# Reordering loads, weight folds and projections in a fused wavelet, gated-recurrence and feed-forward kernel

## Chip, cores and metric

The kernel runs on one core of a Trainium2 chip. The metric is device time in microseconds (us) of one execution. The core's engines work in parallel from their own instruction streams and meet by semaphores: TensorE (PE) multiplies matrices, VectorE (DVE) does elementwise work, reductions and scans, ScalarE (ACT) does activations and copies, GpSimd (POOL) does elementwise work, SyncE (SP) issues DMA transfers, as ACT can too. All tensors are float32 except the quantised feed-forward operands.

## What is computed

The input is 8 images of 256 x 256. They go through a gated three-level Haar transform, then a gated linear recurrence (as in Mamba), then a feed-forward layer quantised per tensor, with residuals around the last two. Cut to what matters here:

```python
# token stage: three levels of Haar analysis, then gates and synthesis
for _ in range(3):
    cur, h, v, d = _dwt2(cur); details.append((h, v, d))
aw  = sigmoid(cur.reshape(B, -1) @ Wa + ba);  rec = cur * aw
for (h, v, d), (Wd, bd) in zip(reversed(details), det_params):
    w = softmax(stack([h, v, d], 1).reshape(B, -1) @ Wd + bd)
    rec = _idwt2(rec, h * w[0], v * w[1], d * w[2])

# recurrence stage, on layernorm(rec)
x_proj, z = split(x @ W_in.T);  x_conv = silu(causal_conv4(x_proj) + conv_b)
Bm, Cm, dt_in = split(x_conv @ W_x.T)              # 16, 16, 512 columns
alpha = sigmoid(0.1 * softplus(dt_in @ W_dt.T + b_dt))
gated = (1 - alpha) * sigmoid(mean(Bm)) * x_conv
h = scan(h * clip(alpha, .01, .99) + gated)        # along the tokens
y = (h * sigmoid(mean(Cm)) + D * x_conv) * silu(z);  out = y @ W_out.T
# then the feed-forward stage on the layernorm of the sum
```

## The kernel before

**Tiling.** The images form two sets of four; each set has 1024 tokens and lies on 128 partitions (32 per image, eight rows of 256 each). The recurrence stage works on four groups (g = 0 to 3) of 512 tokens, that is two images; groups 0 and 1 are set 0, groups 2 and 3 set 1. The 512 inner channels are four tiles (m = 0 to 3) of 128.

**Order of the work.** It is written out by hand, one stream for each engine; each engine executes its stream strictly in order. DVE does the wavelet analysis of both sets (`analyse`), then the dots of set 0 with the gate weights Wa, wd1, wd2, wd3 (`dot`, L875), which wait for those weights. Here wd1, wd2, wd3 are the program's names for levels of 32, 64 and 128 columns, with 36, 144 and 576 KB for each image's copy, four copies each. PE sums the partial dots over partitions (`gate_logits`, L397). Then come gates, synthesis, statistics and `norm(0)` (L955), the dots of set 1 (L1064 to L1067), and the convolutions.

**Folding.** W_dt and W_x are multiplied once by PE into one matrix `fold` (`fold_weights`, L377, four calls of eight fp32 matmul passes into banks 0 to 3; ACT copies each with `take_fold`, L758). `fold_means` (L388) does the same for the two mean rows into bank DZ[0]; ACT copies them to `gw` at L763.

**Turning.** `turn` (L408) transposes half a set of normalised slots on PE, `take_turned` (L646) copies it into `xnT` on ACT. Two of the eight slots of a set are normalised by ACT (`norm_back`, L628), the others by DVE.

**A group.** `project(0, g, m)` (L421) makes channel tile m of x_proj in bank X0 or X0+1 in turn, so tile n waits until the convolution of tile n-2 has ended (`conv_done`). `last_tap` on ACT (L655) writes the first tap, `convolve` on DVE (L977) adds the other three. `silu_x` (L671) makes x_conv from two tiles at a time. `gate_rows(g)` and `time_step(g, m)` (L431) multiply it by `gw` and `fold`; `gate_sigmoid` (L688), `soft_plus` (L663) and `decay` (L695, L696) on ACT follow, then POOL's `gate_inputs` (L334), DVE's `recur` (L989 to L1001) and POOL's `gate_outputs` (L346). `project(1, g, m)` makes z in the DZ banks, `silu_z` (L678) reads it.

**Order inside group(0) on PE before:** tiles 0 and 1 of group 1, gate_rows(0), time step 0, tile 2 of group 1, time step 1, tile 3 of group 1, time steps 2 and 3, z tiles 2 and 3. ACT's `group` follows the same order; `silu_x(1)` comes after the decays of group 0.

**Queues.** SP issues the images, half of wd3, params, W_x, W_dt, the state rows of W_x (`wbc`), W_in and the later weights. ACT issues Wa, wd1, wd2 and the other half of wd3 ahead of its first computing instruction. Later SP spreads the gate rows (L266, L270), and POOL, which issues no DMA, does gate_inputs(0), the merge of the last synthesis of set 1 (L305, L307), deviations(1) (L322) and gate_inputs(1) in this order.

Of the kernel before, what the change touches and what calls it, by code (L numbers as in the profile page):

```python
# [41 lines left out]
def build(nc, x, wa, wd3, wd2, wd1, w_in_t, w_x, w_dt_t, w_out_t, w1_t, w2_t, params, b2_rep, out):  # L42
# [8 lines left out]
    with ctx:  # L51
# [187 lines left out]
        def _(sp):  # L239
# [3 lines left out]
            sp.dma_start(img[:, 3072:4096], x[1, :, 1024:2048]).then_inc(x_loaded1b, 16)  # L243
            for b in (0, 1):
                load_detail(sp, 0, wd3, b)
            sp.dma_start(par[:, :], params[:, :]).then_inc(par_loaded, 16)
# [3 lines left out]
                         w_dt_t.rearrange("(m p) n -> p m n", p=P)).then_inc(wx_loaded, 16)  # L250
            for c in range(2):
                sp.dma_start(wbc[:, c * INNER:(c + 1) * INNER],
                             w_x[c * STATE:(c + 1) * STATE, :]).then_inc(wbc_loaded, 16)
            sp.dma_start(winT[:, :].rearrange("p (k n) -> p k n", k=KT),
                         w_in_t.rearrange("(k p) n -> p k n", p=P)).then_inc(win_loaded, 16)
# [116 lines left out]
        def _(pe):  # L372
# [80 lines left out]
            def group(g):  # L453

                nxt = g + 1 < GROUPS
                same_set = nxt and g % GPS == 0
                if nxt and g != GPS - 1:
                    project(0, g + 1, 0)
                    project(0, g + 1, 1)
                gate_rows(g)  # L460
                time_step(g, 0)
                if same_set:
                    project(0, g + 1, 2)
                time_step(g, 1)
                if same_set:
                    project(0, g + 1, 3)
                if g == GPS - 1:
                    turn(g + 1, (X0, X0 + 1))
                    pe.wait_ge(gate_ready, g + 1)
                    turn(g + 2, (OB, GB))  # L470
                time_step(g, 2)
                time_step(g, 3)
                if g == 0:
                    project(1, g, 2)
                    project(1, g, 3)
                elif g == GPS - 1:
                    project(1, g, 0)
                    pe.wait_ge(xnT_ready, 8)
                    project(0, g + 1, 0)
                    project(0, g + 1, 1)  # L480
                    project(1, g, 1)
                    project(0, g + 1, 2)
                    project(0, g + 1, 3)
                    project(1, g, 2)
                    project(1, g, 3)
                elif nxt:
                    for m in range(MT):
                        project(1, g, m)
# [16 lines left out]
            for it in range(MT):  # L505
                fold_weights(it)
            fold_means()
# [3 lines left out]
            turn(1, (2, 5))  # L511
            pe.wait_ge(win_loaded, 16)
            pe.wait_ge(xnT_ready, 4)
            project(0, 0, 0)
            project(0, 0, 1)
            gate_logits(2, 0, 4)
# [89 lines left out]
        def _(act):  # L606
# [91 lines left out]
            def group(g):  # L698
# [6 lines left out]
                gate_sigmoid(g)  # L705
                nc.scalar.preload_act_table_set("softplus")
                soft_plus(g, 0)
                if same_set:
# [7 lines left out]
                if same_set:  # L716
# [16 lines left out]
                if nxt:  # L733
# [10 lines left out]
            for l, src in ((2, wd1), (1, wd2)):  # L744
                for b in range(IMG):
                    load_detail(act, l, src, b)
# [13 lines left out]
            for it in range(MT):  # L760
                take_fold(it)
            act.wait_ge(fold_summed, MT + 1)
            A(gw[:, :], bank(DZ[0])[:, 0:P * MT], ACT.Copy).then_inc(fold_ready, 1)  # L763
            norm_back(0)
            take_turned(0, (0, 1))
            take_turned(1, (2, 5))
            last_tap(0, 0)
            last_tap(0, 1)
            gate_functions(2, 0, 4)
# [444 lines left out]
```

## Time and profile before

| | |
|---|---|
| median of 3 runs | 300.88 us (298.38 to 301.58) |
| profiled execution | 301.1 us, its span 299.1 us |
| mean granted TensorE clock | 0.937 of full speed |
| busy: PE, DVE, ACT, POOL | 225.9, 247.7, 136.2, 79.2 us |
| transfers | 15.54 MB, 11.20 MB of it read from HBM |

The span runs from the first to the last instruction of the profile; the time of an execution has 2.0 us around it here. Busy time is an average over very different stages. The views used below are the page (busy time, transfers), the chain of waits (what released what, back from the end), the timeline (each engine's instructions in order, with the idle time before them and what ended it) and windows (busy time and granted clock in a stretch). L431 is line 431 of the kernel.

### The profile page before, as it was taken

The page shows a single profiled execution, that of the slowest core. Times are in us where ns is not written, and L with a number is a line of the kernel's source. Part 1 is how long each engine was busy: PE and PEld are TensorE (multiplying, and loading weights), DVE is VectorE, ACT ScalarE, POOL GpSimd, SP SyncE. Part 2 cuts the span into 40 slices and gives each one's busy share as a digit, 9 for nine tenths or more (in the row PEclk, how much of TensorE's full clock was granted, in tenths as well). Part 3 has the DMA queues.
Part 4 walks back from the last instruction along what each step waited for, and adds up shares of the span by engine and source line. Part 5 has one row for each costly group of instructions (what it writes and reads, how often), then busy time and mean ns, then how long its engine had stood idle before and what let it go on. Part 6 is the DMA issues. An engine that isn't in the chain of part 4 may idle for free.

```text
span 299.1 us, 2386 instructions
## 1 busy us (share of the span) xinstructions
PE 225.9 (76%) x734; PEld 120.0 (40%) x736; DVE 247.7 (83%) x475; ACT 136.2 (46%) x146; POOL 79.2 (26%) x65
## 2 busy tenths in 40 slices
PE   0000199778999959998899999999739956962975
PEld 0000134533444324543344465464628832411653
DVE  5983999959936699989999999908996787998995
ACT  0100011534651665776362492256238046995950
POOL 0000002000024632940038014640451110003992
PEclk9999999959999979999999999999977995995699
DMA  7999900000030014010010010110000000000133
GB/s 236 238 265 272 347 1 0 0 0 3 0 70 0 0 27 150 2 24 11 0 35 0 1 35 2 44 27 0 1 0 2 0 1 0 0 2 0 38 123 122
DMA packets 8220, 15.54 MB, mean 52 GB/s; under 512 B 1520, under 2 KB 3824, under 8 KB 8208
## 3 DMA queue, kind: packets, MB, share of 16 engines
q1 hardware_dynamic: 6896, 13.46, 15.3%
q10 hardware_dynamic: 1312, 1.93, 2.8%
q8 instruction: 6, 0.10, 0.1%
q14 instruction: 6, 0.05, 0.1%
HBM read 11.20 MB, written 2.10 MB: 44 GB/s over the span
## 4 chain that ended last, share of the span: by engine, by line
PE 50%; DVE 23%; ACT 7%; DMA 7%; issue 6%; POOL 2%; ACTq 2%; POOLq 1%; DVEq 0%
PE ps L431 24%; PE ps L421 9%; PE ps L449 7%; DMA wave<-in_wd 7%; PE ps L377 6%; DVE small L1150 5%; DVE arena L977 4%; POOL img L316 2%; ACTq L234 2%; DVE img L1165 2%; PE ps L584 1%; DVE lh L875 1%; ACT arena L695 1%; DVE arena L993 1%; ACT L720 1%
## 5 line engine op out<-in xcount | busy, mean ns | idle before, releaser
L421 PE MATMUL ps<-xnT,winT 128*128 128x512 f32 x128 | 60.8, 621 | 5.7 <-DVE arena L977 2.9
L431 PE MATMUL ps<-arena,fold 128*128 128x512 f32 x128 | 56.4, 592 | 0.0
L977 DVE SCALAR_TENSOR_TENSOR arena<-ps,par,arena 128x510 f32<-128x510 f32 (+2 forms) x48 | 35.3, 745 | 13.7 <-ACT arena L655 12.5
L421 PEld LDWEIGHTS ps<-xnT,winT 128*128 128x128 f32 x128 | 24.8, 198 | 38.6 <-issue 31.5
L346 POOL TENSOR_TENSOR wave<-arena 128x512 f32<-128x512 f32 x16 | 22.9, 1434 | 55.5 <-DVE arena L1001 35.5
L334 POOL TENSOR_TENSOR arena<-arena,gates 128x512 f32<-128x512 f32 x16 | 23.1, 1469 | 51.6 <-DMA gates<-gate_row 35.4
L431 PEld LDWEIGHTS ps<-arena,fold 128*128 128x128 f32 x128 | 24.2, 190 | 30.1 <-issue 30.1
L449 PE MATMUL ps<-woutT,wave 128*128 128x256 f32 x128 | 31.3, 407 | 5.3 <-DVE small L1029 5.3
L449 PEld LDWEIGHTS ps<-woutT,wave 128*128 128x128 f32 x128 | 26.1, 206 | 10.1 <-issue 6.2
L397 PE MATMUL ps<-small,ones_blk 128*128 128x9 f32 (+2 forms) x6 | 1.4, 313 | 35.9 <-DVE lh L875 35.9
L322 POOL TENSOR_TENSOR small<-small 128x4 f32<-128x4 f32 x8 | 8.7, 1084 | 66.2 <-DVE small L944 66.2
L663 ACT ACTIVATE arena<-ps,par 128x512 f32<-128x512 f32 x16 | 11.0, 687 | 32.4 <-PE ps L431 32.4
L993 DVE TENSOR_TENSOR_SCAN arena<-arena 128x256 f32<-128x256 f32 x32 | 24.0, 801 | 0.4
L598 PE MATMUL ps<-w2q,wave 128*128 128x256 bf16 x128 | 18.0, 303 | 5.1 <-DVE wave L1173 5.1
L1150 DVE TENSOR_REDUCE small<-arena 128x1 f32<-128x1024 f32 (+1 forms) x17 | 18.4, 1147 | 2.1 <-ACT arena L795 2.1
L655 ACT ACTIVATE arena<-ps,par 128x512 f32<-128x512 f32 x16 | 12.3, 776 | 16.9 <-PE ps L421 16.9
L989 DVE SCALAR_TENSOR_TENSOR arena<-arena 128x512 f32<-128x512 f32 (+1 forms) x13 | 12.6, 972 | 8.5 <-ACT arena L696 8.5
L584 PE MATMUL ps<-wave,w1q 128*128 128x512 bf16 x62 | 17.0, 430 | 3.3 <-DVE wave L1147 3.1
L431 PE MATMUL ps<-arena,gw 128*128 128x512 f32 x32 | 16.0, 646 | 4.2 <-ACT arena L671 4.2
L795 ACT ACTIVATE arena<-ps,small 128x1024 f32<-128x1024 f32 (+1 forms) x17 | 18.1, 1179 | 2.1 <-PE ps L584 2.1
L316 POOL TENSOR_TENSOR img<-img,b2s 128x256 f32<-128x256 f32 x16 | 18.1, 1166 | 0.1
L598 PEld LDWEIGHTS ps<-w2q,wave 128*128 128x128 bf16 x128 | 13.2, 108 | 9.8 <-issue 6.3
(113 smaller groups left out, 334.7 us busy)
## 6 DMA issues: line engine op xcount, KB each, us to landing
img<-in_x SPq DMA_DIRECT2D x4, 512.0 KB, 5.7
gates<-gate_row SPq DMA_DIRECT2D x16, 128.0 KB, 2.3
out<-img SPq DMA_DIRECT2D x7, 256.0 KB, 2.1
wave<-in_wd SPq DMA_DIRECT2D x2, 576.0 KB, 12.0
wave<-in_wd ACTq DMA_DIRECT2D x2, 576.0 KB, 19.0
arena<-in_w_x SPq DMA_DIRECT2D x1, 1024.0 KB, 20.9
arena<-in_w_dt_t SPq DMA_DIRECT2D x1, 1024.0 KB, 26.2
winT<-in_w_in_t SPq DMA_DIRECT2D x1, 1024.0 KB, 22.9
```

What stands on the lines that cost most here:

```text
L316: pool.tensor_tensor(out=h, in0=h, in1=b2s[:, :], op=ADD).then_inc(b2_added, 1)
L334: pool.tensor_tensor(out=rec[g % 2][:, cm], in0=xcv[g % 2][:, cm], in1=gate, op=MUL)\
L346: pool.tensor_tensor(out=yo, in0=rec[g % 2][:, cm].rearrange("p (b g r) -> p b g r", b=2, r=ROWS), in1=silz[:, cm].rearrange("p (b g r) -> ...
L421: last = nc.tensor.matmul(bank(X0 + m % 2 if part == 0 else DZ[m]), lhsT=winT[:, c:c + P], rhs=xnT[:, k * NTOK + g * GRP:k * NTOK + (g + 1 ...
L431: last = nc.tensor.matmul(out, lhsT=w[:, k * stride + at:k * stride + at + P], rhs=xcv[g % 2][:, k * GRP:(k + 1) * GRP], start=k == 0, sto ...
L449: return nc.tensor.matmul(bank(b)[:, 0:SIDE], lhsT=y[n // ROWS][:, at:at + P], rhs=woutT[:, m * SIDE:(m + 1) * SIDE], start=m == 0, stop=m ...
L584: last = nc.tensor.matmul(bank(2 * pair + t // BANK % 2), lhsT=w1q[:, k * HID + m * P:k * HID + (m + 1) * P], rhs=xq[:, k * NTOK + t:k * N ...
L598: last = nc.tensor.matmul(bank(2 + t % 6)[:, 0:SIDE], lhsT=hidq[:, k * NTOK + t * P:k * NTOK + (t + 1) * P], rhs=w2q[:, k * SIDE:(k + 1) * ...
L795: A(hid[:, m * NTOK + at:m * NTOK + at + size], ps[:, b:b + size], ACT.Gelu, scale=s_1, bias=b1s[:, m:m + 1]).then_inc(gelu_done, 1)
L977: ins = V.scalar_tensor_tensor(dst[:, :, j:], src[:, :, 0:SIDE - j], w, dst[:, :, j:], MUL, ADD)
L993: a = step(V.tensor_tensor_scan(st[:, ci], alpha[:, ci], st[:, ci], 0.0, MUL, ADD))
L1150: st = step(V.tensor_reduce(amax_h[:, n:n + 1], hid[:, m * NTOK + at:m * NTOK + at + size], AX.X, MAX, apply_absolute_value=True))
```

## The change

Three things change, all before the second set enters the recurrence.

1. Loads: the four transfers of wd2 move from ACT's queue to SP's, behind the images. On SP, params and the half of wd3 follow, then W_x, W_dt, W_in and only then the state rows of W_x.
2. The fourth `fold_weights` moves behind both turnings of set 0 on PE, and its copy behind `take_turned` on ACT. `fold_means` moves behind the first two projections, its copy behind their taps.
3. In group 0, `project(0, 1, 2)` and `project(0, 1, 3)` run ahead of the time steps of group 0, directly behind gate_rows(0). On ACT their taps and all of `silu_x(1)` run behind gate_sigmoid(0), ahead of the softplus table load. Group 2, which has the same code, keeps its order.

No instruction is added or dropped.

```diff
         @block.sync
             sp.dma_start(img[:, 3072:4096], x[1, :, 1024:2048]).then_inc(x_loaded1b, 16)
+            for b in range(IMG):
+                load_detail(sp, 1, wd2, b)
+            sp.dma_start(par[:, :], params[:, :]).then_inc(par_loaded, 16)
             for b in (0, 1):
                 load_detail(sp, 0, wd3, b)
-            sp.dma_start(par[:, :], params[:, :]).then_inc(par_loaded, 16)
...
+            sp.dma_start(winT[:, :].rearrange("p (k n) -> p k n", k=KT),
+                         w_in_t.rearrange("(k p) n -> p k n", p=P)).then_inc(win_loaded, 16)
             for c in range(2):
                 sp.dma_start(wbc[:, c * INNER:(c + 1) * INNER],
                              w_x[c * STATE:(c + 1) * STATE, :]).then_inc(wbc_loaded, 16)
-            sp.dma_start(winT[:, :].rearrange("p (k n) -> p k n", k=KT),
-                         w_in_t.rearrange("(k p) n -> p k n", p=P)).then_inc(win_loaded, 16)
         @block.tensor, group(g)
                 gate_rows(g)
+                if g == 0:
+                    project(0, g + 1, 2)
+                    project(0, g + 1, 3)
                 time_step(g, 0)
-                if same_set:
+                if same_set and g:
                     project(0, g + 1, 2)
                 time_step(g, 1)
-                if same_set:
+                if same_set and g:
                     project(0, g + 1, 3)
         @block.tensor, start
-            for it in range(MT):
+            for it in range(3):
                 fold_weights(it)
-            fold_means()
             pe.wait_ge(fold_ready, 2)
             turn(0, (0, 1))
             pe.wait_ge(fold_ready, 3)
             turn(1, (2, 5))
+            fold_weights(3)
             pe.wait_ge(win_loaded, 16)
             pe.wait_ge(xnT_ready, 4)
             project(0, 0, 0)
             project(0, 0, 1)
+            fold_means()
             gate_logits(2, 0, 4)
         @block.scalar, group(g)
                 gate_sigmoid(g)
+                if g == 0:
+                    last_tap(g + 1, 2)
+                    last_tap(g + 1, 3)
+                    silu_x(g + 1)
                 nc.scalar.preload_act_table_set("softplus")
                 soft_plus(g, 0)
-                if same_set:
+                if same_set and g:
                     last_tap(g + 1, 2)
...
-                if same_set:
+                if same_set and g:
                     last_tap(g + 1, 3)
...
-                if nxt:
+                if nxt and g:
                     silu_x(g + 1)
         @block.scalar, start
-            for l, src in ((2, wd1), (1, wd2)):
-                for b in range(IMG):
-                    load_detail(act, l, src, b)
+            for b in range(IMG):
+                load_detail(act, 2, wd1, b)
             for b in (2, 3):
                 load_detail(act, 0, wd3, b)
...
-            for it in range(MT):
+            for it in range(3):
                 take_fold(it)
-            act.wait_ge(fold_summed, MT + 1)
-            A(gw[:, :], bank(DZ[0])[:, 0:P * MT], ACT.Copy).then_inc(fold_ready, 1)
             norm_back(0)
             take_turned(0, (0, 1))
             take_turned(1, (2, 5))
+            take_fold(3)
             last_tap(0, 0)
             last_tap(0, 1)
+            act.wait_ge(fold_summed, MT + 1)
+            A(gw[:, :], bank(DZ[0])[:, 0:P * MT], ACT.Copy).then_inc(fold_ready, 1)
             gate_functions(2, 0, 4)
```

## Rows read from the trace of the kernel before

**Rows 1.** The page, part 1: busy us, share of the span and instructions by engine.

```profile
PE 225.9 (76%) x734; PEld 120.0 (40%) x736; DVE 247.7 (83%) x475; ACT 136.2 (46%) x146; POOL 79.2 (26%) x65
```

**Rows 2.** The chain of waits: start us, us, what held it.

```profile
7.92 20.47 DMA wave<-in_wd
...
37.05 16.89 PE ps L377 x32
...
57.53 3.84 ACT xnT L646 x4
...
71.17 8.85 PE ps L421 x20
...
103.81 1.15 ACT arena L696
```

**Rows 3.** Timeline of PE, 104 to 116 us: start, us, engine, line, operation [idle before].

```profile
108.24 5.20 PE L431 MATMUL ps<-arena,gw 128*128 128x512 f32 x8 [4.18 <-ACT arena L671]
```

**Rows 4.** Timeline of DVE, the dots of the first set.

```profile
21.46 0.67 DVE L875 SCALAR_TENSOR_TENSOR lh<-wave 128x384 bf16<-128x384 f32 x1 [1.05 <-DMA wave<-in_wd]
...
28.41 2.19 DVE L875 SCALAR_TENSOR_TENSOR lh<-wave 128x1536 bf16<-128x1536 f32 x1 [5.11 <-DMA wave<-in_wd]
```

**Rows 5.** Timeline of all engines, first normalisation to first convolution.

```profile
51.07 1.38 DVE L955 TENSOR_SCALAR lh<-img,small 128x256 f32<-128x256 f32 x4
...
55.85 1.09 PE L408 MATMUL ps<-ident,lh 128*128 128x128 f32 x8
...
65.29 0.78 ACT L655 ACTIVATE arena<-ps,par 128x512 f32<-128x512 f32 x1 [3.93 <-PE ps L421]
...
66.10 2.31 DVE L977 SCALAR_TENSOR_TENSOR arena<-ps,par,arena 128x510 f32<-128x510 f32 x3 [3.66 <-ACT arena L655]
```

**Rows 6.** Windows: length, PE, PEld, DVE, ACT, POOL busy, granted clock, DMA, GB/s.

```profile
61.00:66.00 5.00, 4.50 (x6) 1.95 (x7) 1.44 (x12) 1.07 (x2) 0.00 (x0) 0.50 0.00 0
80.00:104.00 24.00, 24.00 (x57) 10.31 (x55) 14.32 (x19) 10.21 (x13) 8.83 (x6) 1.00 0.10 22
...
108.20:113.20 5.00, 4.96 (x8) 2.26 (x9) 4.79 (x16) 1.75 (x2) 1.22 (x1) 0.69 0.39 113
242.00:244.00 2.00, 1.80 (x15) 1.62 (x16) 2.00 (x5) 1.09 (x2) 0.00 (x0) 1.00 0.00 0
```

**Rows 7.** Windows of the loading, same columns.

```profile
0.00:21.40 21.40, 0.00 (x0) 0.00 (x0) 16.39 (x54) 1.28 (x1) 0.70 (x6) 1.00 0.94 248
21.40:31.20 9.80, 0.57 (x2) 0.50 (x2) 4.56 (x13) 0.00 (x0) 0.00 (x0) 1.00 1.03 272
```

**Rows 8.** Timeline of ACT's queue, its gate weight issues.

```profile
2.74 5.69 ACTq L234 DMA_DIRECT2D wave<-in_wd  x10
```

**Rows 9.** The page, part 6: issues, KB each, us from issue to landing.

```profile
wave<-in_wd SPq DMA_DIRECT2D x2, 576.0 KB, 12.0
wave<-in_wd ACTq DMA_DIRECT2D x2, 576.0 KB, 19.0
...
arena<-in_w_dt_t SPq DMA_DIRECT2D x1, 1024.0 KB, 26.2
```

**Rows 10.** Timeline of DVE, 80 to 111 us.

```profile
80.25 4.53 DVE L977 SCALAR_TENSOR_TENSOR arena<-ps,par,arena 128x510 f32<-128x510 f32 x6
...
89.46 2.31 DVE L977 SCALAR_TENSOR_TENSOR arena<-ps,par,arena 128x510 f32<-128x510 f32 x3 [4.68 <-ACT arena L655]
...
96.84 0.48 DVE L919 TENSOR_SCALAR wave<-wave,small 128x512 f32<-128x512 f32 x1
...
110.95 1.22 DVE L989 SCALAR_TENSOR_TENSOR arena<-arena 128x1024 f32<-128x1024 f32 x1
```

**Rows 11.** Timeline of DVE, 119 to 140 us.

```profile
119.79 1.38 DVE L990 TENSOR_SCALAR arena<-arena 128x512 f32<-128x512 f32 x1
...
133.96 4.53 DVE L977 SCALAR_TENSOR_TENSOR arena<-ps,par,arena 128x510 f32<-128x510 f32 x6 [1.34 <-ACT arena L655]
...
139.12 0.43 DVE L990 TENSOR_SCALAR arena<-arena 128x512 f32<-128x512 f32 x1
```

## The prediction

> **What bounds the kernel now.** I read the page first: DVE is busy 83% of the span and PE 76% [rows 1]. Neither engine is a roof by itself, and they take turns at setting the time, so what a change is worth has to be read from the places where the chain of waits leaves a dense engine. I therefore read the chain next [rows 2]. Up to 147 us it runs as follows. A gate-weight transfer issued by ACT holds it for 20.47 us, to 28.4. Then come the dots of the first image set on DVE, and from 37.05 the four folds of the step weights on PE, 16.89 us without a break. PE carries it again from 71.17. Near 104 PE runs out of work and the chain crosses to ACT, whose first decay ends at 104.96 and whose Silu of the second group follows the second one; PE goes on at 108.24 after 4.18 us of idle [rows 3]. Everything that the change moves lies before 105 us.
>
> The third view is the timeline around each of these places. On DVE, the dots wait twice for gate weights, 1.05 us for wd2 and 5.11 us for wd3 [rows 4]. After its first normalisation DVE does the dots of the second set, which end at 62.44 (66.10 less the idle before it), and then stands for 3.66 us until the first convolution has its tap [rows 5]. In the windows, PE is busy for all of 80 to 104 (57 matmuls in 24.00 us, 0.42 us each), and comes back at a mean granted clock of 0.69, eight matmuls in 5.0 us where eight at 0.42 take 3.4 [rows 6]. Those are three stalls, and the change has one edit for each.
>
> **Edit 1, gate weights first on two queues.** The 16 DMA engines are nearly always busy (share 0.94) and move 248 GB/s up to 21.4 us, 272 from there to 31.2 [rows 7]. Before, ACT issues four wa, four wd1, four wd2 and two wd3 transfers, while SP already sends W_x and W_dt behind its half of wd3. Bytes that now stand ahead of W_x: images 2.10 MB, wd3 4 x 576 KB = 2.36, wd2 0.59, wd1 0.15, wa 0.02, params 0.02, together 5.23 MB. Up to 21.4 us the queues moved 21.4 x 248 = 5.31 MB, so with nothing else between them the last of wd3 is in at about 21.1 us. The dots of wd1 end at 20.4 (21.46 less its idle) and those of wd2, now without that wait, at 22.3 (28.41 - 5.11 - 1.05) [rows 4]. Both waits go: 6.16 us, and I take all of it, since 21.1 leaves 1.2 us. The bound from below: ACT's last transfer took 20.5 us from its issue at 7.92 [rows 2]. With four issues fewer ahead of it, out of ten that took 5.69 us from 2.74 [rows 8], it is issued at about 5.8; if it takes 20.5 us all the same it lands at 26.3 and only 2.1 us of the 6.16 come. I stand near the upper end because the transfer shared the engines with SP's W_x, which now waits behind.
>
> Does the fold get its weights? W_dt landed 26.2 us after its issue early in SP's queue, at about 31 [rows 9]. Now 5.23 + 2.10 = 7.33 MB must be in: 5.31 by 21.4, and the other 2.02 at 272 GB/s in 7.4 us, so at about 28.8. The first fold can start behind the last gate dot, at 37.05 - 6.16 = 30.9. W_in, now ahead of the state rows of W_x, is wanted at 52 and the state rows at 56. SP's extra four issues cost SP alone, which has nothing else to do before the first gates at 75.
>
> **Edit 2, fourth fold and means behind the turnings.** The folds end at 53.94 [rows 2] and the means take 1.9 more, so the first turning runs at 55.85, though its input (four normalised slots on DVE) is ready at 52.45 [rows 5]. ACT too does the fourth fold's copy and the means' copy before its half of the normalisation. In the old time three folds would end at 53.94 - 3.4 = 50.5 (a fold is eight matmuls, 3.4 us, once past the slow first ones), in the new one, everything 6.2 earlier, at 44.3. The slots are ready at 46.3, so PE waits 2.0 us; that is also the slack W_dt has. Turning 1.1 us, turning again at 47.9 when ACT's two slots are done, 1.1 us; ACT's four copies take 3.84 us [rows 2] and end at 51.6, 61.4 before. Meanwhile PE does the fourth fold, 48.9 to 52.4, then the first projection to 54.1; ACT's tap (0.78 [rows 5]) follows, and it is there at 55.0. DVE ends the second set's dots at 62.44 - 6.16 = 56.3. So DVE finds its tap waiting and loses its whole idle of 3.66 us; the bound from below is in the rivals. The means move behind the second projection, 55.8 to 57.9, and the second set's logits behind them to 58.1; DVE wants those logits after its first convolution (2.31 us), at 58.6. They are hidden by 0.5 us. DVE's next steps (the other three convolutions) keep their lengths and are its own pace. PE, which hangs on them for its banks, starts its contiguous stretch 6.16 + 3.66 = 9.8 us earlier, at 61.4 in place of 71.17.
>
> **Edit 3, projections 2 and 3 of group 1 ahead of the time steps.** PE's work is the same: two projections of 1.7 us change places with time steps of 3.4. They add a wait. Both need conv_done 5 and 6, the first two convolutions of group 1, and the time steps of group 0 are queued behind them on PE, the softplus behind the new Silu on ACT. In the new time gate_rows ends at 73.6, since 28 matmuls of 0.43 lie between it and 61.4; DVE does those two convolutions at 80.25 - 9.8 = 70.45 for 4.53 [rows 10], so they end at 72.7 and 75.0. PE wants them at 73.6 and 75.3: no wait, by 0.9 and 0.3 us. The last two convolutions follow their taps at 76.2 and end at about 80.7. Silu of group 1, which follows the last of them, is done by about 82 and the table load behind it at about 83. The first softplus then starts some 2.6 us after its time step (73.6 + 3.4 for the two projections + 3.4 = 80.5), but nobody waits: the DZ banks are wanted again at 91 at the earliest, and the later three come at PE's pace, 3.4 apart. So PE runs through from 61.4 past 94.3 (108.24 - 4.18 - 9.8), where it used to stop: gate_rows of group 1 needs both Silu halves, ready since 82. The 4.18 us of idle and the 1.6 us of low clock behind it go [rows 3, 6]: 5.8 us.
>
> What is late next? DVE's front of the second set. The last synthesis moves from 96.84 to 80.7, and with it POOL's merge, the statistics and the normalisation behind it. The first recursion started 14.1 us after that synthesis, at 110.95 [rows 10], and could now start at 94.8; the first decay, 104.96 - 9.8 [rows 2], releases it at 95.2. PE turns the second set three products of 3.4 us after 94.3, at 104.6, with its input ready by 95, and the recursions end at 117 where the tap of group 2, for which DVE stood 1.34 us, comes at 133.96 - 15.6 = 118.4 [rows 11]. POOL's gate product (about 78 to 83) now lies under that synthesis. A clip on DVE that takes 0.43 (at 139.12) took 1.38 with POOL at work (at 119.79) [rows 11]: 1 us more. Two to four such cost 2 to 4 us on DVE, of which 1.3 are covered by that last gap. I take nothing and keep up to 2.5 us.
>
> **Sum.** 6.16 + 3.66 + 4.18 + 1.6 = 15.6 us, all carried by PE, and from 129 us on all engines keep their relative order. The profiled execution took 301.1 us (span 299.1 plus 2.0 around it), the median is 300.88: 285.5 by the one, 285.3 by the other.
>
> **A rule that speaks against it.** After fold three PE has only 2.2 us of turnings between 44.3 and 48.9. Before, two turnings next to each other at 242 to 244 ran at a granted clock of 1.00, but from 61 to 66 us, after turnings with gaps, the clock was at its lower level, 0.50 [rows 6]. The Trainium skill ("TensorE: Matmul & The Clock Gate", Part 4: PE-mode transpose) says that transposes do not count as PE-busy in the way matmuls do. By that rule the fourth fold would be more likely to meet the lower clock; the row at 242 to 244 only shows that a short stretch of them does not lower it.
>
> **Rivals.**
> A. The clock falls in the turnings. For it: the row at 61 to 66. Against it: a fold now follows them at once, where PE stood still before. At 0.50 the fourth fold takes 6.8 us instead of 3.4; 1.3 is covered, so 2.1 us are lost, with the first projection at 0.50 too 3.8. Time 287.4 to 289.1, say 288. This is also what the page's rule would give.
> B. ACT's wd3 stays slow. The bound above, 4.0 us less gain, 289.3. For it: wd3 took 19.0 us to land on ACT's queue, 12.0 on SP's [rows 9]. Against it: the byte count.
> C. DVE becomes the releaser at the set crossing, by POOL under the last synthesis: up to 2.5 us, 286.5 to 288. For it: the 1.38; against it: the two gaps that cover.
> D. Slower: the new in-order wait. PE's two projections wait for convolutions 5 and 6 with the time steps behind them. From 0.3 us of lateness of DVE on, every us costs PE one. To lose all 15.6 and 3 more, DVE would have to be 19 us late against PE; its longest stand there is 4.68 us [rows 10], the wait for a tap that the edit itself brings forward. 304 or more.
> E. No change: wd3 is not earlier and W_in or W_dt holds the fold back. W_dt would have to land at about 49 to use up the 2 us of slack and the 15.6. 301.
>
> **How the numbers follow.** Chances: forecast (283.5 to 286.9) 0.62, A 0.13, B 0.12, C 0.07, D 0.03, E 0.03. The likeliest is 285.3. Below it lies only the scatter: the three runs before spread 3.2 us, so 283.3. Above, the range must take in A, B and C: 289.5. A measurement of this kernel tells about 1%, 3 us, from no change; all cases but D and E are beyond it: faster 0.94, same 0.03, slower 0.03.
>
> **What would show it.** Right: no wait of the dots for a gate weight; the last first-set dot at 30.3; first fold near 30.9; PE idle about 2 us ahead of the first turning; DVE with no stand of over 1 us between dots and first convolution; PE unbroken from about 61 to 113; group 1's gate_rows at 94 at full clock. Wrong: a wd wait left over (B), matmuls of 0.85 in the fourth fold (A), PE waiting for DVE's convolutions 5 and 6 (D), DVE's convolution of group 2 later than its tap (C).

## The result and the profile after

The changed kernel takes 288.06 us (median of 4 runs, 287.89 to 288.79), the one before 300.09 in the same comparison (298.38 to 301.58). The ratio is 0.9665, 95% interval 0.9625 to 0.9705: faster by about 3.4%. The forecast was 285.3, 15.6 us below before; the median lies 2.8 above it and inside the range. The ratio on the 300.88 shown ahead of the forecast would give 290.8, which is outside: the kernel before scatters by 3 us, and the two ways of saying it differ by that much.

The profiled execution took 287.92 us, its span 286.0, against 301.1 and 299.1. Of the 13.1 us in the span, 11.7 come at the edits: four projection matmuls of the second image set, the last in that stretch that wait for DVE and the same in both kernels, start on PE at 135.17 where they started at 146.86. At 210 us the difference is still 11.7 (209.99 for 221.68). The other 1.4 come behind that, in stretches of low clock whose length differs between runs of kernels that are the same there: the 64 matmuls from 210 on took 16.86 us before and 16.13 after, and 15.85 to 17.02 in five of the kernels below. I don't count them to the change. So the question is the 3.9 us between 15.6 and 11.7.

All lines of the kernel have moved by a few: the projection is L423, the time step's product L433, the fold L379, the means L390, the turning L410, the logits L399, the dot L885, the convolution L987, the tap L661. The page, part 1, and the chain of waits (start, us, what held it):

```profile
PE 220.8 (77%) x734; PEld 118.5 (41%) x736; DVE 249.3 (87%) x475; ACT 136.5 (48%) x146; POOL 79.9 (28%) x65
```

```profile
5.95 18.98 DMA wave<-in_wd
...
50.43 1.94 PE ps L410 x8
52.37 4.19 PE ps L379 x8
56.56 3.43 PE ps L423 x8
60.00 1.98 PE ps L390 x16
65.18 8.85 PE ps L423 x20
74.03 3.43 PE ps L433 x8
77.47 3.43 PE ps L423 x8
80.90 13.75 PE ps L433 x32
95.38 1.28 ACT L730
97.82 1.15 ACT arena L702
103.16 1.84 DVE arena L1003 x3
...
135.17 1.98 PE ps L423 x4
```

PE is busy for 5 us less (225.9 in [rows 1]) with the same 734 matmuls: that is low clock that is gone, not work. A transfer of gate weights still stands at the head of the chain, as in [rows 2]. PE's contiguous stretch starts at 65.18 in place of 71.17, 6.0 us earlier and not 9.8. At 94.65 the chain crosses to ACT as it did before (L730 is the table load, L702 a decay), but it does not come back to PE at the second group's gates, where PE now runs without a break: DVE takes it up at 99.85 and holds it through the recursions (L1003) and the convolutions of group 2 until 135.17.

**The first edit** is read on DVE's timeline, where [rows 4] had two waits:

```profile
21.37 0.66 DVE L885 SCALAR_TENSOR_TENSOR lh<-wave 128x384 bf16<-128x384 f32 x1
...
24.95 2.19 DVE L885 SCALAR_TENSOR_TENSOR lh<-wave 128x1536 bf16<-128x1536 f32 x1 [2.91 <-DMA wave<-in_wd]
```

The wait for wd2 is gone, of the 5.11 us for wd3 2.91 are left. The page's part 6 (KB each, us from issue to landing) says which queue was the later one: no longer ACT's, as in [rows 9], but SP's.

```profile
wave<-in_wd ACTq DMA_DIRECT2D x2, 576.0 KB, 13.4
wave<-in_wd SPq DMA_DIRECT2D x2, 576.0 KB, 16.1
```

**The second edit** is read on PE's timeline and on DVE's:

```profile
33.00 0.59 PE L399 MATMUL ps<-small,ones_blk 128*128 128x3 f32 x2 [10.24 <-DVE lh L885]
33.45 12.16 PE L379 MATMUL ps<-arena 128*128 128x512 f32 x24
49.11 1.06 PE L410 MATMUL ps<-ident,lh 128*128 128x128 f32 x8 [3.51 <-DVE lh L965]
50.43 1.94 PE L410 MATMUL ps<-ident,lh 128*128 128x128 f32 x8 [0.25 <-issue]
52.16 4.40 PE L379 MATMUL ps<-arena 128*128 128x512 f32 x8
```

```profile
59.13 2.31 DVE L987 SCALAR_TENSOR_TENSOR arena<-ps,par,arena 128x510 f32<-128x510 f32 x3
62.33 0.17 DVE L897 TENSOR_TENSOR small<-ps,par 128x12 f32<-128x12 f32 x1 [0.89 <-PE ps L399]
```

DVE's stand of 3.66 us ahead of its first convolution [rows 5] is down to 0.14 (the dots end at 58.99). A new one of 0.89 us has come behind that convolution: the second set's logits, which I had hidden by 0.5 us, are late. PE stands for 3.5 us ahead of the turnings, the second turning takes 1.94 us where the first takes 1.06, and the fold behind it 4.19.

**The third edit** is read in the windows (length; PE, PEld, DVE, ACT, POOL busy; granted clock; DMA share; GB/s), here with the others of this section:

```profile
14.90:21.40 6.50, 0.00 (x0) 0.00 (x0) 6.33 (x23) 0.00 (x0) 0.00 (x0) 1.00 1.03 214
...
50.40:53.80 3.40, 3.37 (x10) 2.44 (x11) 3.40 (x3) 3.29 (x4) 0.00 (x0) 0.50 0.00 0
98.00:104.00 6.00, 6.00 (x16) 2.65 (x15) 5.83 (x17) 5.86 (x7) 1.22 (x1) 1.00 0.51 152
```

The second group's gate products start at 97.90 without any idle time ahead of them and run at the full clock, where [rows 3] had 4.18 us of idle and [rows 6] a clock of 0.69.

### The profile page after: what moved, and what is told of

Same layout as the page of the kernel before. It is cut to its first block, busy times and chain, and to the rows that moved or that the text cites. A ratio compares the mean times of both kernels' runs of the same rounds, so it can differ in the third digit from the quotient of the medians.

```text
span 286.0 us, 2386 instructions
## 1 busy us (share of the span) xinstructions
PE 220.8 (77%) x734; PEld 118.5 (41%) x736; DVE 249.3 (87%) x475; ACT 136.5 (48%) x146; POOL 79.9 (28%) x65
## 3 DMA queue, kind: packets, MB, share of 16 engines
q10 hardware_dynamic: 864, 1.34, 2.3%
## 4 chain that ended last, share of the span: by engine, by line
PE 43%; DVE 37%; issue 7%; DMA 7%; ACT 4%; SPq 2%; DVEq 0%; ACTq 0%
PE ps L433 18%; PE ps L423 10%; PE ps L451 7%; DMA wave<-in_wd 7%; DVE small L1160 6%; DVE arena L987 4%; DVE arena L1003 3%; DVE arena L1008 2%; DVE arena L999 2%; DVE arena L1000 2%; DVE arena L1011 2%; PE ps L604 2%; DVE wave L1183 2%; DVE img L1175 2%; PE ps L410 2%
## 5 line engine op out<-in xcount | busy, mean ns | idle before, releaser
L423 PE MATMUL ps<-xnT,winT 128*128 128x512 f32 x128 | 57.8, 597 | 3.0 <-DVE arena L987 3.0
L433 PE MATMUL ps<-arena,fold 128*128 128x512 f32 x128 | 56.1, 592 | 0.0
L348 POOL TENSOR_TENSOR wave<-arena 128x512 f32<-128x512 f32 x16 | 22.9, 1430 | 54.8 <-DVE arena L1011 35.5
L423 PEld LDWEIGHTS ps<-xnT,winT 128*128 128x128 f32 x128 | 23.8, 190 | 34.5 <-issue 26.8
L987 DVE SCALAR_TENSOR_TENSOR arena<-ps,par,arena 128x510 f32<-128x510 f32 (+2 forms) x48 | 35.1, 744 | 2.6 <-ACT arena L661 1.3
L433 PEld LDWEIGHTS ps<-arena,fold 128*128 128x128 f32 x128 | 24.2, 190 | 30.1 <-issue 30.1
L451 PE MATMUL ps<-woutT,wave 128*128 128x256 f32 x128 | 30.5, 400 | 5.3 <-DVE small L1039 5.3
L399 PE MATMUL ps<-small,ones_blk 128*128 128x9 f32 (+2 forms) x6 | 1.5, 330 | 32.4 <-DVE lh L885 32.4
L1003 DVE TENSOR_TENSOR_SCAN arena<-arena 128x256 f32<-128x256 f32 x32 | 24.0, 800 | 0.4
L661 ACT ACTIVATE arena<-ps,par 128x512 f32<-128x512 f32 x16 | 12.3, 776 | 12.7 <-PE ps L423 12.7
L379 PE MATMUL ps<-arena 128*128 128x512 f32 x32 | 16.6, 676 | 0.0
## 6 DMA issues: line engine op xcount, KB each, us to landing
wave<-in_wd ACTq DMA_DIRECT2D x2, 576.0 KB, 13.4
```

The costliest lines, as they stand in the source:

```text
L348: pool.tensor_tensor(out=yo, in0=rec[g % 2][:, cm].rearrange("p (b g r) -> p b g r", b=2, r=ROWS), in1=silz[:, cm].rearrange("p (b g r) -> ...
L423: last = nc.tensor.matmul(bank(X0 + m % 2 if part == 0 else DZ[m]), lhsT=winT[:, c:c + P], rhs=xnT[:, k * NTOK + g * GRP:k * NTOK + (g + 1 ...
L433: last = nc.tensor.matmul(out, lhsT=w[:, k * stride + at:k * stride + at + P], rhs=xcv[g % 2][:, k * GRP:(k + 1) * GRP], start=k == 0, sto ...
L451: return nc.tensor.matmul(bank(b)[:, 0:SIDE], lhsT=y[n // ROWS][:, at:at + P], rhs=woutT[:, m * SIDE:(m + 1) * SIDE], start=m == 0, stop=m ...
L987: ins = V.scalar_tensor_tensor(dst[:, :, j:], src[:, :, 0:SIDE - j], w, dst[:, :, j:], MUL, ADD)
L1003: a = step(V.tensor_tensor_scan(st[:, ci], alpha[:, ci], st[:, ci], 0.0, MUL, ADD))
```

## The experiments

The theories at the start: (1) the 2.7 us missing at the first edit are a matter of how fast wd3's transfers can move, or else of W_x beside them or of ACT's queue; (2) the 1.1 missing at the second are low clock in the turnings and the late logits, or else the order as such; (3) the third edit gives all that it was costed at. Each kernel is the changed one with the edit shown. Kernels that are set against the same time of the kernel before ran on one chip with it; between groups only the ratios are compared.

### The three parts one by one

Before took 299.22 us here (13 runs, 296.43 to 302.42).

**The first edit alone** (the second and third undone).

> The kernel before with the new load order alone (edit 1). Theory, terms add up: the dots wait 2.9 us for wd3 instead of 6.2 in two waits, so everything behind moves 3.5 us earlier and nothing else changes: the fold, the stand of the tap (3.66 us) and PE's idle of 4.2 us ahead of the second group's gate rows all stay; about 297.5 against 301. Rival, the load gain is taken back later because the set's first turning is bound by something else than the dots: within 1 us of the kernel before.

296.04 us, ratio 0.9922 (0.9879 to 0.9966). The wait for wd3 is 3.33 us. DVE's stand for the tap is still there, with 1.64 us, and PE has its 4.18 us of idle ahead of the second group's gates, now at 103.51. In its trace PE is 4.7 us ahead there, and its span is 4.4 us shorter; the ratio says 2.3 us (1.0 to 3.6). The trace of before against which all this is read took 301.1 us, near the upper end of its 13 runs here.

**Without the first edit** (only the two queues' orders as before).

> The changed kernel with the old load order (edits 2 and 3 without 1). Theory, terms add up: 3.5 us more than the changed kernel, about 291.5, wd waits of 1.05 and 5.1 us back, DVE without a stand of over 1 us before its first convolution, no PE idle before the second group's gate rows. Rival, the wait that PE has ahead of the first turning (3.5 us in the changed kernel) hides part of the loads: the loss is under 2 us.

291.6 us, ratio 0.976 (0.9681 to 0.9838). Both waits are back (1.61 and 4.72 us), and PE's stretch starts at 69.30, 4.1 us later than with the edit. The logits' stand is 0.89 and the second turning 1.92 here too: both belong to the second edit.

**Without the second edit.**

```diff
-            for it in range(3):
+            for it in range(MT):
                 fold_weights(it)
+            fold_means()
             turn(0, (0, 1)); turn(1, (2, 5))
-            fold_weights(3)
```

> The changed kernel with the old fold order (edits 1 and 3 without 2). Theory: what edit 2 brings is the 3.5 us stand of the tap less the 0.9 us in which DVE waits for the second set's logits, 2.6 us: about 290.5, with a stand of DVE of about 3.6 us back. Rival: edit 2 brings nothing because the clock falls in the turnings in both orders and its cost is the same or more: within 1 us of the changed kernel.

290.5 us, ratio 0.9722 (0.9653 to 0.9791). PE's timeline:

```profile
53.77 1.06 PE L410 MATMUL ps<-ident,lh 128*128 128x128 f32 x8 [0.69 <-issue]
57.63 3.67 PE L423 MATMUL ps<-xnT,winT 128*128 128x512 f32 x8 [2.81 <-ACT xnT L651]
...
65.51 4.99 PE L423 MATMUL ps<-xnT,winT 128*128 128x512 f32 x11 [0.72 <-DVE arena L985]
```

This is the surprise of the set. The turnings are late as before, but the eight matmuls of the first projections take 3.67 us, where the stretch before was at half clock [rows 6]. DVE stands only 1.43 us for its tap, and PE's stretch starts at 65.51, 0.33 us later than with the edit. In the first kernel of this section the same eight matmuls took 5.37. So in the trace of before some 2.2 of the 3.66 us that I wanted to remove by order (3.66 less the 1.43 of this kernel) were low clock.

**Without the third edit.**

```diff
-                if g == 0:
-                    project(0, g + 1, 2); project(0, g + 1, 3)
-                if same_set and g:
+                if same_set:
```

> The changed kernel with the old order in group 0 (edits 1 and 2 without 3). Theory: edit 3 alone is worth the 4.2 us idle of PE and the 1.6 us of low clock behind it, 5.8 us: about 293.8, with both back. Rival: DVE's front of the second set (synthesis under POOL's product, then statistics and recursions) would set the crossing anyway, so the old order costs less than 4 us.

294.8 us, ratio 0.9862 (0.9797 to 0.9927). PE's timeline and window:

```profile
102.58 6.56 PE L433 MATMUL ps<-arena,gw 128*128 128x512 f32 x8 [4.18 <-ACT arena L674]
```

```profile
102.58:109.20 6.62, 6.62 (x9) 2.87 (x10) 6.43 (x18) 1.74 (x3) 1.22 (x1) 0.56 0.52 158
```

The idle time of 4.18 us is back, and the low clock behind it, here 3.0 us of it (eight matmuls in 6.56 us, where the changed kernel's eight take 3.60). The third edit is worth 6 to 7 us, and its gain is idle and clock together.

### What makes wd3 late

**W_x held back until all of wd3 is in**; before took 298.29 us here.

```diff
                 load_detail(sp, 0, wd3, b)
+            sp.wait_ge(wd_loaded[0], IMG * 16)
```

> The changed kernel, with SP issuing W_x and everything behind it only once all of wd3 has landed. Theory 1, W_x shares the engines: about 0.5 MB of W_x went through before the last of wd3 (5.7 MB moved by 25.0 us, 5.2 belong to images and gate weights); without it wd3 lands near 22.5, the wait for it falls from 2.9 to 0.5 us, and the folds are late by the time that W_x and W_dt then take (2.1 MB at 350 GB/s, 6 us, ready at about 31 with the fixed latency): 1 to 2 us faster than the changed kernel. Theory 2, wd3's own transfers are slow (the rate falls to 204 to 217 GB/s between 14.9 and 25.0 us with every engine busy): it lands at 24 to 25 as before, and the kernel is the same or slower by up to 1 us.

288.89 us, ratio 0.967 (0.9609 to 0.973). DVE's timeline, then the windows:

```profile
24.35 2.19 DVE L886 SCALAR_TENSOR_TENSOR lh<-wave 128x1536 bf16<-128x1536 f32 x1 [2.14 <-DMA wave<-in_wd]
```

```profile
0.00:22.90 22.90, 0.55 (x2) 0.50 (x2) 18.12 (x60) 1.28 (x1) 0.70 (x6) 1.00 0.94 228
...
14.90:21.40 6.50, 0.00 (x0) 0.00 (x0) 6.33 (x21) 0.00 (x0) 0.00 (x0) 1.00 1.03 213
21.40:22.40 1.00, 0.05 (x1) 0.08 (x1) 0.81 (x4) 0.00 (x0) 0.00 (x0) 1.00 0.90 184
22.40:23.40 1.00, 0.52 (x2) 0.42 (x2) 0.00 (x0) 0.00 (x0) 0.00 (x0) 1.00 0.43 94
23.40:24.40 1.00, 0.00 (x0) 0.00 (x0) 0.05 (x1) 0.00 (x0) 0.00 (x0) 1.00 0.02 6
```

With nothing beside them the transfers still move 213 GB/s with every engine busy. The last bytes are written at about 22.9 (a share of 0.43 in the window from 22.4, next to nothing in the one from 23.4), and the dot starts at 24.35, some 1.4 us later. The difference to 24.95 is 0.6 us. But in the traces of the eight kernels that share the changed kernel's loads this dot starts anywhere from 24.64 to 25.60, so what one trace of this kernel says of W_x's cost is 0.3 to 1.2 us.

**Three of the four copies of wd3 read from other tensors** (so the gates are other ones), one run:

> The changed kernel with three of the four copies of wd3 replaced by as many bytes of other weights (W_in, w1, W_dt) in the same shape and to the same place, so the gates of the finest level are computed from wrong weights in this run. Theory 1: the four transfers are slow because they read the same 576 KB of memory; then the rate between 14.9 and 25.0 us rises from 210 to over 260 GB/s and the wait for wd3 falls from 2.9 to under 1 us. Theory 2: they are slow by their form (rows of 6 KB to 32 partitions each) or by sharing with W_x: wait and rate stay within 0.5 us and 10 GB/s.

290.85 us, a wait of 2.72 us, 215 GB/s: four reads of the same weights are not what is slow.

**Each of the four transfers written to all 128 partitions**, the same 576 KB as 128 rows of 4.5 KB; the weights stand in the wrong places, so the gates are wrong. One run each, before 299.37; the second kernel holds W_x back as well.

```diff
-                load_detail(sp, 0, wd3, b)
+                src = wd3.rearrange("m o -> (m o)").rearrange("(p n) -> p n", p=P)
+                sp.dma_start(WD[0][0][:, b * 1152:(b + 1) * 1152], src)
```

> The changed kernel with each of the four wd3 transfers written to all 128 partitions (a quarter of the columns each, 128 rows of 4.5 KB) instead of to 32 (96 rows of 6 KB): same source, same bytes, same queues, still cut over 16 engines; the gates of the finest level are computed from misplaced weights in this run. Theory 1, the 32 partitions are what slows wd3: the rate between 14.9 and 21.4 us rises from 214 GB/s to 260 or more, the last of wd3 is in by 21 and the wait for it falls from 2.9 to 1 us or less. Theory 2, the slowness comes with the small transfers of wd1 and wd2 ahead on both queues or the length of the rows: 205 to 230 GB/s and a wait of 2.3 us or more.

> The same with SP issuing W_x only once wd3 has landed, so that nothing but images and gate weights is in flight; to be compared with the run that held W_x and kept the 32 partitions (last bytes near 23.0 us, wait over at 24.35; the gates of the finest level are computed from misplaced weights). Theory 1: last bytes by 21.0, wait over by 22.3, 1.3 us behind the last bytes. Theory 2: within 0.5 us of 23.0 and 24.35.

285.21 and 284.84 us. The windows of the first, then of the second:

```profile
14.90:21.40 6.50, 0.00 (x0) 0.00 (x0) 6.33 (x23) 0.00 (x0) 0.00 (x0) 1.00 1.03 395
```

```profile
14.90:21.40 6.50, 0.00 (x0) 0.00 (x0) 6.33 (x21) 0.00 (x0) 0.00 (x0) 1.00 0.67 240
```

The share of busy engines is the same 1.03 and the rate is 395 GB/s instead of 214. No dot waits for a weight; the last of the first set ends near 30.0 in both, and in the second the engines fall idle within the window. With the same bytes, queues and source, what sets the rate is how they are written: a transfer of wd3 in the kernel fills one image's block of 32 partitions, here it fills all 128. The rows also became shorter, 4.5 KB for 6. No run separates the two; the next kernel was to do so and failed for another reason. The Trainium skill ("SBUF — State Buffer", Door 1: The DMA port swizzle) says that what counts is how many of SBUF's 16 DMA ports the partitions reach, and gives an asymptote of about 218 GB/s for 32 partitions and 436 for 128; the window's 214 agrees, and 395 lies somewhat below the second.

**Loads of all four blocks in one transfer each**, with the source repeated four times along an outer dimension; before took 299.6 us here, and the second kernel has the means early too (below).

```diff
+            src = wd3.rearrange("(k g n) o -> k g (n o)", k=3, g=RB)[k]
+            queue.dma_start(w, src.unsqueeze(0).broadcast_to([b1 - b0, RB, 1536]))
```

> The changed kernel with wd3 cut by its three planes instead of by images: two transfers of one plane to all 128 partitions, and one plane in two halves of 64 partitions; the same rows of 6 KB, the same bytes, two transfers on each queue. Theory 1, writing to 32 partitions at a time is what slows wd3 (213 GB/s with nothing else in flight): the rate from 14.9 to 21.4 us rises to 260 or more, the last byte is in by about 21 and the wait for wd3 falls from 2.9 to 1 us or less; 286. Theory 2, the rows or the mixture with the small transfers are what counts: rate 205 to 225, wait 2.5 to 3 us, time unchanged.

> wide_wd3 and means_early together. Theory: the two gains add, 1 to 2.5 us and 0.9 us: 285 to 286. Rival: with the gates earlier, PE's folds end closer to the first turning and the means no longer fit, so that one of the two gains is lost.

313.47 us, ratio 1.0488 (1.0408 to 1.0568), and 315.33, ratio 1.0532 (1.0451 to 1.0613): the expectation missed. DVE's timeline and a window:

```profile
50.93 2.19 DVE L892 SCALAR_TENSOR_TENSOR lh<-wave 128x1536 bf16<-128x1536 f32 x1 [28.89 <-DMA wave<-in_wd]
```

```profile
21.40:31.40 10.00, 0.57 (x2) 0.50 (x2) 0.64 (x4) 0.00 (x0) 0.00 (x0) 1.00 0.37 115
```

The engines are busy for 0.37 of that window, so most of the time most of them had nothing to do, though the dot was waiting for the load. It says nothing on the partitions. The Trainium skill ("DMA: Bandwidth & Descriptors", Why a DMA increments its semaphore by 16 and not by 1) says that a transfer goes to the largest number of engines up to 16 that divides the slowest dimension of both sides, which with a slowest dimension of 4 or 2 would be 4 or 2; the low share agrees.

**wd3 laid out for it in DRAM**: the host stores it four times over, one copy a block of 32 rows, and each of the four transfers carries a quarter of the columns to all 128 partitions. The gates are the right ones. Before took 299.72 us here (7 runs); the second kernel has the means early too.

```diff
-            for b in (0, 1):
-                load_detail(sp, 0, wd3, b)
+            for c in (0, 1):
+                c = slice(c * 1152, (c + 1) * 1152)
+                sp.dma_start(WD[0][0][:, c], wd3[:, c])
```

> The changed kernel with wd3 laid out four times over in DRAM (once for each image, as the bias b2 already is for every partition), so that its four transfers each write a quarter of the columns of all 128 partitions; same bytes into SBUF, same queues, right gates. Theory: as with the misplaced weights, about 390 GB/s from 14.9 us on, no wait for wd3, all behind 2.9 us earlier: 285.2. Rival: reading 2.3 MB of different addresses instead of 0.6 MB four times costs what the form brings: wait of 1 us or more.

> rep_wd3 with fold_means moved into PE's stand ahead of the first turning. Theory: the 0.89 us stand of DVE for the second set's logits goes as well: 284.3. Rival: the first projections meet the lower clock, which then sets the tap, and the means bring nothing.

285.42 us, ratio 0.9528 (0.9467 to 0.9589), and 285.28, ratio 0.95 (0.9428 to 0.9572). They beat both kernels; with each other they can't be told apart. The window and PE's timeline of the first:

```profile
14.90:21.40 6.50, 0.00 (x0) 0.00 (x0) 6.33 (x23) 0.00 (x0) 0.00 (x0) 1.00 1.02 394
```

```profile
29.90 0.59 PE L404 MATMUL ps<-small,ones_blk 128*128 128x3 f32 x2 [7.24 <-DVE lh L890]
...
58.21 12.26 PE L428 MATMUL ps<-xnT,winT 128*128 128x512 f32 x24 [0.64 <-DVE arena L992]
```

The last dot of the first set is 3.1 us earlier (29.90 for 33.00) and no dot waits: this is what the first edit was costed at.

### What holds the second edit

Four orders of the same work (the last with a repeated fold). The first two share 298.29 us for before, the other two 299.6.

**The second set's logits ahead of the means.**

> The changed kernel with gate_logits(2) ahead of fold_means on PE, and the gate functions ahead of the copy of the means on ACT. Theory: DVE's 0.89 us stand for the second set's logits goes, since PE has them at 60.3 and DVE wants them at 61.4; PE's long stretch begins 0.9 us earlier, 287.1 against 288.0. Rival: the third projection, which then waits behind the means, becomes the releaser of the third convolution and nothing is gained.

287.73 us, ratio 0.9621 (0.9558 to 0.9684). The 0.89 us is gone, and DVE stands 1.08 us for its third tap (65.77) instead. The projections behind the means met the low clock: 0.50 from 62 to 64.

**The fourth fold ahead of the turnings on PE, the means behind.**

> The changed kernel with the fourth fold ahead of the turnings again on PE (its copy on ACT and the means stay where the change put them). Theory: it fits into the 3.5 us that PE stands before the first turning, so the turnings are not delayed, the clock does not fall in them (1.06 us for each, not 1.94 for the second), and the first projection starts at about 54.3 instead of 56.4; the logits are then there at 60.4 and the 0.89 us stand of DVE goes: 287.1. Rival: the first turning then waits for the fold and, the clock falling behind the turnings as in the kernel before, the first projections run at half the clock and the tap comes later than 59.1: the same or slower.

289.31 us, ratio 0.9678 (0.9614 to 0.9742). The fold fills PE's stand, the turnings are not late (49.39) and take 1.04 and 1.06 us. PE's timeline shows what comes of it:

```profile
54.57 5.37 PE L423 MATMUL ps<-xnT,winT 128*128 128x512 f32 x8 [2.90 <-ACT xnT L651]
```

PE now stands 2.90 us for ACT's copies, and the projections run low: the order with the fold behind the turnings is there to fill that stand.

**The means in PE's stand ahead of the turnings.**

> The changed kernel with fold_means moved on PE into its stand ahead of the first turning (behind the third fold); the fourth fold stays behind the turnings, the copies on ACT where they are. Theory: 2.0 us of small matmuls fit into a stand of 3.5 us; the second set's logits come at about 60.3 and DVE's 0.89 us stand for them goes, with no new stand for the third tap, since PE reaches the third projection at once; PE's long stretch starts at 64.3 instead of 65.2, about 287.1. Rival: the clock falls earlier since PE does less in the stretch that follows, and the tap becomes late.

288.2 us, ratio 0.9655 (0.957 to 0.974). No stand for logits or tap is left and PE's stretch starts at 63.70, 1.5 us earlier, yet the median doesn't differ from the changed kernel's by what can be measured.

**The fourth fold done twice**, once in the stand, so that PE doesn't pause; this adds 3.4 us of PE work where it had none.

> The changed kernel with one fold done twice: the fourth fold is also computed, and thrown away, in PE's 3.5 us stand ahead of the first turning. It adds 3.4 us of PE work where PE had none. Theory, the clock at the turnings falls because PE stood before them: the second turning takes 1.06 us instead of 1.94 and the fold behind it 3.4 instead of 4.2, the first projection starts 1.7 us earlier and the stand for the logits goes; 287.1. Rival: the turnings themselves lower the clock whatever stands before them; the second one or the fold behind it is slow again and the time stays at 288.

289.18 us, ratio 0.967 (0.9599 to 0.9742). The turnings, the fold and the first projections all run at full clock. Then it falls all the same, in the windows of PE behind them, and DVE has a stand of 0.88 us at the third tap:

```profile
62.00:64.00 2.00, 2.00 (x3) 0.74 (x3) 1.93 (x3) 0.21 (x1) 0.00 (x0) 0.50 0.00 0
```

```profile
65.99 4.53 DVE L989 SCALAR_TENSOR_TENSOR arena<-ps,par,arena 128x510 f32<-128x510 f32 x6 [0.88 <-ACT arena L663]
```

So the theory that this stretch of low clock is bought off by filling one gap falls. In each of the four orders some part of PE's work ran at half clock: the turnings with the means early, the first projections with the fold first, and the projections behind the means in the other two. Over the window from 45 to 66 us the mean granted clock was 0.92 in all four, as in the changed kernel, against 1.00 in the kernel without the second edit. None of the four can be told from the changed kernel by its time (ratios 0.9621 to 0.9678, the changed kernel's 0.9665).

## Why the prediction missed

The direction, the chain and the three places were as forecast; the size was not, and the step that failed is the term of the first edit. In numbers, at PE: forecast 6.16 + 3.66 + 5.8 = 15.6, measured 3.46 + 2.53 + 5.95 - 0.25 = 11.7.

**First edit, 6.16 forecast, 3.46 measured: the term that failed.** "With nothing else between them the last of wd3 is in at about 21.1 us" took the count of bytes by the mean rate of [rows 7]. The count was right: in the kernel with W_x held back the window up to 22.9 us gives 22.9 x 228 = 5.2 MB. The 248 GB/s was a mean over the images, W_x and the gate weights, and the change takes just the fast ones, W_x, out of the mixture. This window of the kernel before has W_x beside wd3:

```profile
14.90:21.40 6.50, 0.00 (x0) 0.00 (x0) 5.34 (x18) 0.00 (x0) 0.00 (x0) 1.00 1.08 271
```

The detail weights alone move 214. That is 1.8 us (22.9 for 21.1); 1.4 pass between the last byte and the dot, which I had at zero; 0.6 go to W_x, which SP issues right behind (one trace against one, 0.3 to 1.2 by the scatter given above). Together 24.9, where DVE is ready at 22.0. My bound from below (2.1 of 6.16) held, but its reason, ACT's queue, was wrong: the transfer that came last was one of SP's, issued at 5.95 (the head of the chain). Rival B had the place and nearly the size (4.0 less gain for 2.7), not the mechanism.

**Second edit, 3.66 forecast, 2.53 measured.** The stand ahead of the first convolution went, all but 0.14. The step "they are hidden by 0.5 us" failed: the second turning and the fourth fold took 0.9 and 0.8 us more at low clock, the logits came late and DVE stands 0.89. That is rival A at about half its price, since the clock was low from 50.4 for 3.4 us only. The kernel with the logits ahead of the means has the same turnings behind a pause of 3.21 us, and there they took 1.06 each and the fold 3.60, at full clock. So the turnings make low clock behind them possible, not certain. The rule of the Trainium skill ("TensorE: Matmul & The Clock Gate", Part 4: PE-mode transpose), that transposes do not count as PE-busy as matmuls do, agrees with the window at 0.50, and the other kernel's trace shows that it does not settle a case by itself. PE's wait ahead of the turnings was 3.5 us, not 2.0, because three folds took 12.2 us in place of the 13.4 that I read from [rows 2]: the slow matmuls at their head were fewer. How much the edit is worth stays open: undoing it moves PE's stretch by 0.33 us in one trace, and the ratio from 0.9665 to 0.9722, which is 1.7 us, with intervals that overlap.

**Third edit, 5.8 forecast, 5.95 measured.** The wait (4.18, and 0.17 more ahead of it) and the 1.6 us of low clock went, and undoing the edit alone brought back 4.18 and 3.0. PE doesn't wait for convolutions 5 and 6, so rival D didn't happen. Rival C did, for 0.25 us in place of up to 2.5; DVE's timeline of the changed kernel:

```profile
84.48 1.46 DVE L929 TENSOR_SCALAR wave<-wave,small 128x512 f32<-128x512 f32 x1
85.86 1.75 DVE L930 SCALAR_TENSOR_TENSOR lh<-wave,small 128x512 f32<-128x512 f32 x1
87.53 0.74 DVE L931 SCALAR_TENSOR_TENSOR lh<-wave,small 128x512 f32<-128x512 f32 x1
...
122.28 4.52 DVE L987 SCALAR_TENSOR_TENSOR arena<-ps,par,arena 128x510 f32<-128x510 f32 x6
```

The first two steps of the synthesis lie under POOL's gate product and take about 1.0 us more each (0.48 in [rows 10], 0.74 for the third of these, which is like the second). The stand of 1.34 us for the tap of group 2 [rows 11] covers most of it and is gone: the convolutions at 122.28 follow DVE's own work. They start 11.7 us earlier (122.28 for 133.96), while PE's time step behind the second group's gates starts 11.9 us earlier (101.34 for 113.28); the difference is the 0.25. So "all carried by PE" did not hold to the end: from 99.85 to 135.17 the chain is DVE's, and what PE gains ahead of it beyond DVE's pace is lost there.

**Still open:** what the second edit is worth (0.33 us by one trace, 1.7 by the ratios); and why the same eight projections took 6.38, 5.37 and 3.67 us in kernels with the same order ahead of them. That is a spread of 2.7 us, where the stand that I costed from the one trace of before was 3.66.

## What to carry to other kernels

A mean rate of the DMA engines over a stretch must not be used for one kind of transfer in it: ask for each how many partitions it writes, above all when a change takes the others away. And where two engines run nearly abreast, an edit that speeds up one hands the chain to the other, as it did here behind 99.85 us. Small weights that are needed by blocks of partitions are better stored once per block in DRAM and loaded across all partitions. And where a stand is filled by reordering, look first whether the work before it ran at full clock in that trace; if it didn't, the stand may not be there in the next run.

## What was unexpected of the hardware

- Four transfers of 576 KB, each to 32 partitions and with all engines busy (share 1.03), moved 214 GB/s, and two queues with different blocks in flight didn't help; the same bytes to 128 partitions moved 395.
- From the last bytes of a load to the start of the instruction that waits for it passed some 1.4 us.
- A source repeated over an outer dimension of 4 left the DMA engines at a share of 0.37 over 10 us while the dot waited: 28.9 us for 2.36 MB.
- A pause of 2.8 us on PE was followed by eight projections in 5.37 us in one kernel and in 3.67 in another. Up to there the two kernels have the same order, so one trace doesn't say what clock will be granted behind a pause.
